# Two attentions and two expert layers on one core: gates, sums and reloads moved in among the last expert blocks

## What was changed

Six things are changed together.

- Gates: `gates_dve` is cut into 12 parts. They run one at a time, after the outputs of block 20 and of blocks 24 to 34; ACT takes the exponential ahead of block 24.
- Rows of nothing later: the first 28 blocks (20 and one for each expert) hold all that belongs to batches 0 to 3. SP, ahead of loading block 37, waits for the sends of blocks 24 to 27 and loads the returned rows of batches 0 to 3. The region ends are padded ahead of blocks 16 to 19 and no longer 12 to 15.
- Sums: DVE combines batch 0 after blocks 35 and 36; in the second expert phase also batch 1 after blocks 37 and 38. Batches 4 to 7 are loaded in the second attention by ACT, after the step ahead of the first one, and at the end by SP after all sends.
- Next rows: the statistics of batch 0 of the second attention are taken after block 36, POOL scales them ahead of the sends of block 37, and the normalised rows, their turning and their halves follow the last block on each engine.
- In the last step of the last batch of each attention DVE makes the low halves of the units of kinds 0 and 2, two in four, with a semaphore of their own.
- The last batch's output products start ahead of the turning of blocks 0 and 1, which now follow the second and the third of four; DVE takes the homes of block 2 later.

```diff
--- before.py
+++ after.py
@@ -30,6 +30,7 @@
 
 PIECE = 512
 PIECES = 6
+LAST_LOW = (0, 2)
 FIRST_WEIGHTS = 2
 
 LOADS = 6
@@ -90,6 +91,10 @@
     def casts(self, unit):
 
         return sum(u % NT in self.cast_on_dve for u in range(unit + 1))
+
+    def last_low(self, st, unit):
+
+        return st.is_last_batch() and st.g == STEPS - 1 and unit % NT in LAST_LOW
 
     def lows(self, on_dve, unit):
 
@@ -185,7 +190,7 @@
             self.cast = new(f"{phase}_cast")
         if a.low_on_dve:
             self.low_dve = new(f"{phase}_low_dve")
-        self.low_pool = new(f"{phase}_low_pool")
+        self.low_pool, self.low_last = new(f"{phase}_low_pool"), new(f"{phase}_low_last")
 
         self.mixed, self.recip, self.normed = (new(f"{phase}_{n}") for n in ("mixed", "recip", "normed"))
 
@@ -353,7 +358,12 @@
     par = st.g % 2
     h, kc = divmod(u, NT)
     on_dve = kc in a.low_on_dve
-    wait(pe, s.low_dve if on_dve else s.low_pool, st.count(a.lows(on_dve, UNITS - 1), a.lows(on_dve, u)))
+    if a.last_low(st, u):
+        pe.wait_ge(s.low_last, sum(a.last_low(st, v) for v in range(u + 1)))
+    elif st.is_last_batch() and st.g == STEPS - 1:
+        pe.wait_ge(s.low_pool, st.count(UNITS, sum(not a.last_low(st, v) for v in range(u + 1))))
+    else:
+        wait(pe, s.low_dve if on_dve else s.low_pool, st.count(a.lows(on_dve, UNITS - 1), a.lows(on_dve, u)))
     if kc == 0:
         wait(pe, s.normed, st.count(GROUP, h - 1))
     if u == 0:
@@ -437,7 +447,8 @@
 
 
 def attention_pe(pe, m, a, s):
-    pe_turn_x(pe, m, s, 0)
+    if a.name == "a":
+        pe_turn_x(pe, m, s, 0)
 
     def ends(last):
         wait(pe, s.v_free, last.count(a.values, a.values))
@@ -571,7 +582,14 @@
         for p in range(2):
             act_keep_y(act, m, s, last, p)
 
-    every_step(act, lambda st, **k: act_step(act, m, a, s, st, **k), ends)
+    def step(st, **k):
+        act_step(act, m, a, s, st, **k)
+        if a.name == "b" and (st.b, st.g) == (-1, STEPS - 1):
+            wait_all_sent(act, s.before)
+            for b in range(BACK, B):
+                load_back(act, m, s.before, b)
+
+    every_step(act, step, ends)
 
 
 def pieces():
@@ -677,7 +695,7 @@
     else:
         wait(eng, s.exped, st.count(UNITS, u + 1))
     eng.tensor_tensor(m.pl[:, r, q0:T], m.pf[:, r, q0:T], m.ph[:, r, q0:T], ALU.subtract)\
-        .then_inc(s.low_dve if kc in a.low_on_dve else s.low_pool, 1)
+        .then_inc(s.low_last if a.last_low(st, u) else s.low_dve if kc in a.low_on_dve else s.low_pool, 1)
 
 
 def dve_norm(dve, m, s, st, h):
@@ -755,7 +773,7 @@
                 at, there = (st, ahead) if ahead < UNITS else (n, ahead - UNITS)
                 if there % NT in a.cast_on_dve:
                     dve_cast(dve, m, a, s, at, there)
-                if there % NT in a.low_on_dve:
+                if there % NT in a.low_on_dve or a.last_low(at, there):
                     low_half(dve, m, a, s, at, there)
             elif task == "WA" and main and st.g == 0 and not st.is_first():
                 dve_add_output(dve, m, s, st.b - 1)
@@ -825,7 +843,7 @@
             x = target(a, task, n, n2, prep, queries)
             if task == "R" and (main if ahead < UNITS else prep):
                 at, there = (st, ahead) if ahead < UNITS else (n, ahead - UNITS)
-                if there % NT not in a.low_on_dve:
+                if there % NT not in a.low_on_dve and not a.last_low(at, there):
                     low_half(pool, m, a, s, at, there)
             elif task[0] == "L" and x is not None:
                 pool_split_low(pool, m, a, s, x, int(task[1]))
@@ -845,7 +863,8 @@
 
 
 def attention_pool(pool, m, a, s, g):
-    pool_scale_next(pool, m, s, 0)
+    if a.name == "a":
+        pool_scale_next(pool, m, s, 0)
     pool.wait_ge(s.scaled, 3)
     pool.memset(m.keys[HD:HD + 1, :, 1, :, :], -1.0).then_inc(s.ones_set, 1)
     pool.wait_ge(s.ones_set, 1)
@@ -1305,25 +1324,34 @@
     act.activation(m.logit[:, :, :], m.logit[:, :, :], ACT.Exp).then_inc(s.r.exped, 1)
 
 
-def gates_dve(dve, m, s):
+def gates_dve(dve, m, s, part):
 
     all_ = [P, TILES, EXPERTS]
     over = lambda v: v.unsqueeze(2).to_broadcast(all_)
-    link = linker(dve, s, REST_STEPS[2] + 7)
-
     gate, total = m.logit[:, :, :], m.gate_sum[:, :]
-    dve.tensor_tensor(gate, gate, over(m.best[:, 0, :]), ALU.subtract).then_inc(s.gate_logit, 1)
-    dve.wait_ge(s.r.exped, s.turn + 1)
-    link(dve.tensor_reduce(total, gate, AX.X, ALU.add))
-    link(dve.reciprocal(total, total))
-    link(dve.tensor_tensor(gate, gate, over(total), ALU.mult))
-    for k, one in enumerate((m.one1, m.one2)):
+    link = linker(dve, s, REST_STEPS[2] + 6 + part)
+    if part == 0:
+        dve.tensor_tensor(gate, gate, over(m.best[:, 0, :]), ALU.subtract).then_inc(s.gate_logit, 1)
+    elif part == 1:
+        dve.wait_ge(s.r.exped, s.turn + 1)
+        link(dve.tensor_reduce(total, gate, AX.X, ALU.add))
+    elif part == 3:
+        link(dve.tensor_tensor(gate, gate, over(total), ALU.mult))
+    elif part in (4, 6):
+        one = m.one1 if part == 4 else m.one2
         link(dve.tensor_tensor(one[:, :, :], gate, one[:, :, :], ALU.mult))
-        link(dve.tensor_reduce(m.gate[:, k, :], one[:, :, :], AX.X, ALU.add))
-    link(dve.tensor_tensor(total, m.gate[:, 0, :], m.gate[:, 1, :], ALU.add))
-    link(dve.tensor_scalar(total, total, GATE_FLOOR, None, ALU.max))
-    link(dve.reciprocal(total, total))
-    link(dve.tensor_tensor(m.gate[:, :, :], m.gate[:, :, :], total.unsqueeze(1).to_broadcast([P, TOP, TILES]), ALU.mult))
+    elif part in (5, 7):
+        k = part // 2 - 2
+        link(dve.tensor_reduce(m.gate[:, k, :], (m.one1, m.one2)[k][:, :, :], AX.X, ALU.add))
+    elif part == 8:
+        link(dve.tensor_tensor(total, m.gate[:, 0, :], m.gate[:, 1, :], ALU.add))
+    elif part == 9:
+        link(dve.tensor_scalar(total, total, GATE_FLOOR, None, ALU.max))
+    elif part in (2, 10):
+        link(dve.reciprocal(total, total))
+    else:
+        link(dve.tensor_tensor(m.gate[:, :, :], m.gate[:, :, :], total.unsqueeze(1).to_broadcast([P, TOP, TILES]),
+                               ALU.mult))
 
 
 GATED = REST_STEPS[2] + 7 + 11
@@ -1340,12 +1368,16 @@
 
 
 
-ROWS_AT, PADS_AT = 8, range(12, 16)
+ROWS_AT, PADS_AT = 8, range(FULL - 4, FULL)
 TURN_AT, LOGITS_AT, PLACES_AT = 3, 5, 7
 ROUTE_AT = {3: ("rK",), 4: ("rA", "rB"), 5: ("rC", "rD"), 6: ("rE", "rF")}
 REST_AT = (7, 8, 9)
 SCALE_AT, LOW_AT, SEND_AT, SENDS = 0, 1, 7, 2
 NORM_AT = 1
+
+BACK_AT, BACK = 37, MIDDLE + 1
+GATES_AT, EXP_AT = (20, *range(24, 35)), 24
+COMBINE_AT, SEE_AT, SCALE_X_AT = range(35, 39), 36, 37
 
 
 def blocks_sp(sp, m, s, a, at):
@@ -1368,6 +1400,12 @@
             sp.wait_ge(s.blocks.padded, (s.turn + 1) * (16 * EXPERTS))
             sp.wait_ge(s.r.scattered, (s.turn + 1) * (16 * TILES * TOP))
             sp.wait_ge(s.table, 3)
+        if block == BACK_AT:
+
+            for done in range(FULL + EXPERTS - UNROLL, FULL + EXPERTS):
+                wait_sent(sp, s, done)
+            for b in range(BACK):
+                load_back(sp, m, s, b)
         slot = sp.value_load(m.expert[0:1, 1, block:block + 1], min_val=0, max_val=SLOTS - BLOCK)
 
         wait(sp, s.blocks.in_kept, s.first + block - UNROLL + 1)
@@ -1448,7 +1486,7 @@
     return eng.value_load(m.expert[0:1, 0, block:block + 1], min_val=0, max_val=EXPERTS - 1)
 
 
-def blocks_pe(pe, m, s, a, at):
+def blocks_pe(pe, m, s, a, at, then):
     pe.wait_ge(s.table, 1)
     experts = {}
 
@@ -1458,10 +1496,10 @@
 
 
     pe.wait_ge(at.y_kept, Step(B - 1, STEPS - 1).count(2, 2))
-    block_turn(pe, m, s, 0)
-    block_turn(pe, m, s, 1)
     for t in range(NT):
         pe_output(pe, m, a, at, B - 1, t)
+        if t in (1, 2):
+            block_turn(pe, m, s, t - 1)
     up(0)
     up(1)
 
@@ -1480,15 +1518,19 @@
         if block + 2 < BLOCKS:
             up(block + 2)
         block_down(pe, m, s, block, block % UNROLL, experts.pop(block))
-
-
-def blocks_act(act, m, s, at):
+    if then is not None:
+        pe_turn_x(pe, m, then, 0)
+
+
+def blocks_act(act, m, s, at, then):
     act.wait_ge(s.table, 1)
     for block in range(BLOCKS):
         j = block % UNROLL
         if block == NORM_AT:
             route_rows_normed(act, m, at, B - 1)
             route_high(act, m, at, B - 1)
+        if block == EXP_AT:
+            gates_act(act, m, s)
         e = expert_of(act, m, s, block)
         act.wait_ge(s.blocks.up, s.first + block + 1)
 
@@ -1504,9 +1546,11 @@
             wait(act, s.blocks.gelu, (s.first + block) * 2 + (half + 1))
             act.activation(m.gh[:, j, 2 * half:2 * half + 2, :], m.gf[:, j % 2, 2 * half:2 * half + 2, :], ACT.Copy)\
                .then_inc(s.blocks.high, 1)
-
-
-def blocks_dve(dve, m, s, at):
+    if then is not None:
+        act_start(act, m, then)
+
+
+def blocks_dve(dve, m, s, at, then):
     dve.wait_ge(s.table, 1)
 
     def take_homes(block):
@@ -1546,14 +1590,14 @@
```

(58 more changed lines are left out.)

## What the kernel has to compute

```python
x = L0_attn_a_x                                    # (8, 512, 128) float32
x = x + attn_a(layernorm(x))                       # 16 heads of 64, 4 key heads, rotary, causal
x = x + moe(layernorm(x))
x = x + attn_b(layernorm(x))                       # 16 heads of 64, not causal
x = x + moe(layernorm(x))

def moe_forward(x, Wg, bg, W1, b1, W2, b2):        # 8 experts, 128 -> 512 -> 128, the best 2 of each token
    gates = softmax(x @ Wg + bg)
    mask = one_hot(top_k(gates, 2)).sum(axis=-2)
    g = gates * mask
    g = g / maximum(sum(abs(g)), 1e-12)
    h = gelu(einsum('btd,edh->bteh', x, W1) + b1)
    eo = einsum('bteh,ehd->bted', h, W2) + b2
    return einsum('bte,btd->btd', g, eo)           # each token: the gated sum over its experts
```

## The kernel as it stood

| | |
|---|---|
| median of 3 runs | 1949.61 us (1949.04 to 1956.69) |
| the profiled execution's own time | 1956.65 us |
| its span in the trace | 1954.7 us |
| PE busy | 1710.6 us (88%) |
| DVE busy | 1564.0 us (80%) |
| POOL busy | 1473.4 us (75%) |
| ACT busy | 1408.8 us (72%) |

### Profiler output for the unedited kernel

The page is one execution under the profiler, slowest core; times in us unless marked ns, Lnnn a source line. Parts: engine busy times, 40 slices in busy tenths (PEclk is TensorE's granted clock), DMA queues, the critical chain, the costliest instruction groups (busy, mean ns, idle before and its releaser), DMA issues.

```text
span 1954.7 us, 57334 instructions
## 1 busy us (share of the span) xinstructions
PE 1710.6 (88%) x20768; PEld 1222.1 (63%) x20768; DVE 1564.0 (80%) x3535; ACT 1408.8 (72%) x3157; POOL 1473.4 (75%) x1599
## 2 busy tenths in 40 slices
PE   5889999898989896796699999999999999986892
PEld 2566667676766675685255666666666666655792
DVE  5888887879787875686699797979797979795887
ACT  3776776767776773686488787878787878784692
POOL 4777978888888875576377788888888888883773
PEclk9999999999999998998799999999999999997996
DMA  5421212122221221333422222323232323211435
GB/s 165 112 82 48 58 47 61 49 55 58 52 60 49 61 53 29 83 99 94 115 67 67 70 76 66 80 59 82 61 79 67 78 65 77 72 44 32 113 94 154
DMA packets 167315, 143.27 MB, mean 73 GB/s; under 512 B 24000, under 2 KB 157888, under 8 KB 166912
## 3 DMA queue, kind: packets, MB, share of 16 engines
q1 hardware_dynamic: 149840, 114.34, 22.9%
q0 software_dynamic: 9088, 18.70, 3.0%
q10 hardware_dynamic: 8112, 6.58, 1.2%
HBM read 30.12 MB, written 23.15 MB: 27 GB/s over the span
## 4 chain that ended last, share of the span: by engine, by line
PE 42%; POOL 20%; DVE 16%; issue 8%; ACT 8%; DMA 3%; SPq 2%; ACTq 1%; DVEq 0%; POOLq 0%
POOL pl L679 7%; PE pj L389 6%; POOL returned L1583 6%; PE st L343 5%; PE mx L285 5%; PE st L344 5%; DVE maxes L740 4%; PE pv L367 3%; PE pv L370 2%; PE pv L372 2%; DVE ph L667 2%; DVE x L1617 2%; PE pj L245 2%; POOL slots_in L1080 2%; PE pj L247 2%
## 5 line engine op out<-in xcount | busy, mean ns | idle before, releaser
L679 POOL TENSOR_TENSOR pl<-pf,ph 128x512 f16<-128x512 f32 (+3 forms) x1024 | 979.9, 981 | 256.1 <-ACT ph L464 170.1
L462 ACT ACTIVATE pf<-st 128x512 f32<-128x512 f32 (+3 forms) x1024 | 529.1, 517 | 224.1 <-PE st L347 139.5
L740 DVE TENSOR_REDUCE maxes<-mx 128x1 f16<-128x512 f32 (+3 forms) x1024 | 567.6, 583 | 48.1 <-PE mx L288 44.0
L464 ACT ACTIVATE ph<-st 128x512 f16<-128x512 f32 (+3 forms) x896 | 454.9, 508 | 0.0
L367 PE MATMUL pv<-vb,ph 128*128 128x66 f16 x3328 | 411.8, 194 | 41.3 <-POOL pl L679 38.7
L367 PEld LDWEIGHTS pv<-vb,ph 128*128 128x128 f16 x3328 | 313.2, 97 | 162.9 <-POOL pl L679 88.5
L370 PE MATMUL pv<-vb,ph 128*128 128x64 f16 x3328 | 410.9, 194 | 0.0
L372 PE MATMUL pv<-vb,pl 128*128 128x66 f16 x3328 | 409.0, 192 | 0.0
L343 PE MATMUL st<-turned,kt 128*128 128x512 f16 (+3 forms) x1024 | 350.2, 342 | 21.6 <-ACT ph L464 15.8
L285 PE MATMUL mx<-kt,turned 128*128 128x512 f16 (+3 forms) x1024 | 341.5, 343 | 14.4 <-DVE maxes L740 12.9
L344 PE MATMUL st<-turned,kt 65*128 65x512 f16 (+3 forms) x1024 | 351.9, 344 | 0.0
(11 more groups left out here) (222 smaller groups left out, 3856.1 us busy)
## 6 DMA issues: line engine op xcount, KB each, us to landing
turned<-halves SPq DMA_DIRECT2D x256, 128.0 KB, 2.4
kt<-halves SPq DMA_DIRECT2D x480, 64.0 KB, 2.0
turned<-halves SPq DMA_DIRECT2D x256, 64.0 KB, 2.1
halves<-slots_in SPq DMA_DIRECT2D x78, 129.0 KB
rope<-in_w_dram SPq DMA_DIRECT2D x16, 256.0 KB, 3.2
send<-send SPq DMA_DIRECT2D x16, 256.0 KB, 2.7
yt<-returned SPq DMA_DIRECT2D x12, 256.0 KB, 5.0
returned<-ob,to POOLq DMA_INDIRECT x156
```

Of the source, the lines that this page charges most:

```text
L462: last = act.activation(m.pf[:, r, q0:T], m.st[:, u % 2, q0:T], ACT.Exp, scale=HD ** -0.5)
L464: last = act.activation(m.ph[:, r, q0:T], m.st[:, u % 2, q0:T], ACT.Exp, scale=HD ** -0.5)
L679: eng.tensor_tensor(m.pl[:, r, q0:T], m.pf[:, r, q0:T], m.ph[:, r, q0:T], ALU.subtract)\
L740: dve.tensor_reduce(m.maxes[:, h // 2, qt, h % 2:h % 2 + 1], m.mx[:, k % 2, 0:(qt + 1) * P if a.causal else T], AX.X, ALU.max).then_inc(s. ...
```

## Measured

Faster: a run takes 1.6% less time than it did.

| | before | after |
|---|---|---|
| median | 1950.74 us (1949.04 to 1956.69) | 1921.56 us (1915.92 to 1922.17) |
| ratio, 95% interval | | 0.9839 (0.9810 to 0.9867) |
| profiled execution's own time | 1956.65 us | 1921.17 us |
| its span | 1954.7 us | 1919.4 us |

The kernel is 29 us faster by the medians, 31 us by the ratio, which compares the means.

The account below looks back on a forecast made before the run. PE was taken to bound the blocks, with the change acting mostly where PE stands still or has finished. The terms -15 +3 -6 -7 +3 gave -22 us, so 1928 us, range 1914 to 1941.

Parts of the forecast that it names:

- The seam: Between first experts and second attention: turning at about 919 instead of 935, 15 us gained, less 3 for reloads and contention.
- The entry: Entry to the blocks, twice: output products started ahead of the first turning use PE's idle gap, about 3 us gained each.
- The shared low halves: Last step of attention: sharing relieves POOL but loads DVE, already 9.62 of 10 us busy; nothing was counted.
- The tail: Last 15 us, DMA 0.92 busy: four of eight reloads, 2 MB, leave it, 8 us at 249 GB/s; 7 gained.
- The blocks: Inside the blocks: DVE's free 0.4 us per block about covers a gate step, then sums; 3 us lost over both turns.
- The strongest way to end slower: Reloads ahead of blocks 37 and 38, 1 us stalls in the last fifteen blocks: 30 us lost, about 1955; slower 0.04.

## Review

### Why the prediction came out right, and which of its terms were off

The forecast was 1928 us, 22 us less, within 1914 to 1941; the kernel was measured at 1921.56, 29 us less (ratio 0.9839, 0.9810 to 0.9867). It reasoned that PE bounds the blocks and that the change acts where PE stands still or has finished. That reasoning held; several of its sizes did not, and one part was missing.

The engines: PE multiplies, DVE works on vectors, ACT applies functions and issues some transfers, POOL scatters rows, SP issues the loads. A stage below is the time between the same two instructions in the traces before and after.

The main cause, outright: PE's idle time on both sides of the expert blocks is filled. The larger part lies at their entry and early in them. A kernel with only the entry parts (output products first, shared low halves, later padding) took 1936.56 us, ratio 0.9907 (0.9887 to 0.9927), which is 18 of the 31 us by ratio. In it the time from an attention's last kept y (ACT's copy of the attention's turned result) to the first block's output fell from 28.96 and 27.28 us to 21.99 and 22.05, and from block 8 to block 12 from 20.78 and 18.84 to 16.34 and 16.57. The smaller part is the work that stood behind the last expert block, with PE idle, and now runs among the last blocks. Against the kernel with only the entry parts, the moved gates, sums, reloads and next rows shorten the stage from the last block to the turned rows by 21.5 us and the end by 11.9, and 17.9 are paid back in late blocks and in the next attention's first steps: 15.4 us by the stages, 15.0 by the medians, 13 by the ratios.

Point by point:

- **The seam: -15 and +3 were forecast.** From the last block's output to the turned rows the stage fell from 23.81 to 3.53 us, 20.3. The reading that the turning follows POOL's scaling was right: POOL scales at 902.90, ahead of its last four sends, and PE turns at 906.55. It was forecast to turn about when POOL's last send ends, and turned 3.7 us before that (910.23). What is given back was mis-sized by a factor of three: 8.9 us (57.47 to 66.39 from the turned rows to the first kept y of the next attention), not 3. The cause is shown. ACT issued eight transfers of 256 KB in a row and did no other work for 7.18 us; with the same eight spread over a step the stage took 58.89 us instead of 66.39. Contention in memory, to which the forecast gave a part, has little left: the 7.5 us between those two are ACT's 7.18 and 0.3 more. The last 1.4 us above the kernel before are a table load of 1.28 us on ACT, which the forecast did not have: the gates' exponential no longer stands last in the expert phase, so the next attention loads the exponential's table itself. The Trainium skill, "DMA: Bandwidth & Descriptors", section "Issuing engines are not separate DMA queues", says the time a sequencer takes to initiate a DMA is usually small beside the DMA. One alone agrees with it (at most 0.40 us for 256 KB that took 2.7 to 4.6 us to land); eight in a row, 8.15 us on ACT where each took 4.0 to 7.8 us to land, do not.
- **The entry: -6 was forecast, for the order of the output products alone.** The stages from the last y to the first output fell by 6.4 and 4.3 us, 10.7 together. The idle time was there, as read from PE's 4.01 busy of 10 us, and larger than was counted: it also held the turning of blocks 0 and 1 and DVE's copies between them. In the kernel without shared low halves the new order brought the two stages from 28.96 and 27.28 us to 21.99 and 22.20.
- **The shared low halves: 0 was forecast, because DVE was busy 9.62 of 10 us.** With POOL alone making them, the last two steps of the second attention took 40.68 us and with sharing 38.21, so 2.5 us were gained there, and 0.1 in the first attention's. DVE's 9.62 us were not all work: one operation on 8 columns took 3.96 us there in the kernel before, and the same one 0.17 us in the first attention; in the changed kernel DVE is busy 8.17 of 10 us in the same part of the step, with the low halves on top. That POOL's operations held it up is likely, as it ended at 1762.31 and three subtractions of POOL in a row at 1762.28, but was not tried by itself. At the entry of the first experts, sharing gives 3.5 us without the new order (25.43 us where neither has 28.96) and nothing that shows with it (22.55, and 21.99 with the order alone). Whether it pays on the whole stays open: without it the median was 1930.23 us, 8.7 above the changed kernel's, over four executions from 1919.7 to 1936.66, and no stage of the fastest, which was profiled, is longer by more than the 2.5.
- **The padding: not in the sum at all.** This is the step that failed. It stood in the change as one constant. With it put back alone the kernel took 1931.17 us (ratio 0.9879, 0.9857 to 0.9901) and the stretch from block 8 to block 12 went from 16.5 to 22.3 and from 16.6 to 20.1 us: 9.3 us. Against the kernel before, the stretch fell by 4.3 and 2.2, 6.5 us. SP stops there at the first padding, ahead of block 12's load, until DVE has the last batch's counts: 12.8 us in the kernel before, 12.7 with the padding put back.
- **The tail: -7 was forecast, 10.6 measured** (33.74 to 23.13 us). The two megabytes that leave it were read rightly: 8 us at the 249 GB/s of the kernel before. The other 2.4 us are that SP starts the last reloads 6.5 us after the last block's output, where it was 8.9, as POOL's last send ends 5.1 us after that output and no longer 7.6. The moved gates are no part of that: DVE had computed them by 1926.4, while POOL was sending until 1928.6.
- **The blocks: +3 was forecast, +10.8 measured** (5.15 and 5.66, from block 12 to block 38). The gate steps cost almost nothing: from block 24 to block 33, nine blocks, it took 25.86 and 26.06 us in the two phases where it had taken 25.68 in both, so DVE's 0.4 us of slack in a block did cover a step, as forecast. The exponential costs 1.7 us each time, for two table loads of 1.28 us on ACT and a 0.42 us instruction in the path of block 24's GELU. The Trainium skill, "ScalarE: Activation LUTs", section "What ACT_TABLE_LOAD costs", gives 1.28 us for the load and 1.38 for the drain; the trace agrees on the load, and an estimate by that page for two switches, 5.3 us, is three times what the blocks lost. Most of the rest is lost from block 33 to block 38, 3.0 and 3.6 us, where sums and statistics hold up the low halves that PE waits for (one block of 4.33 us around block 36) and the reloads hold up a block load.
- **The strongest way to end slower** was 2 MB of reloads ahead of the loads of blocks 37 and 38. It is real, and smaller than was priced. In ten such stretches of five kernels block 34 came 3.6 to 9.5 us behind block 33, and 2.85 us with the reloads issued behind the last load. In the changed kernel's own profile it cost 0.7 and 1.7 us. Gate steps and table loads did not stall each of the last fifteen blocks by 1 us, as that case supposed: nine blocks together lost 0.2 and 0.4 us, and the exponential 1.7 once in each phase.

So it was in part luck that the total came near, by terms that were off and partly cancelled: each gain that was named came out larger than counted, the padding was missing, and the payback in the second attention and in the blocks was three times as large as counted or more.

What stays open: why the stretch of block 34 ranges so widely with the same code. Two parts of it can be read. PE stood still for 0.5 to 3.6 us, mostly for a block load; and in the four longest of the ten (6.5 to 9.5 us) the granted clock fell to 0.50 behind the wait and PE's products took twice as long for about 3 to 7 us, while it stayed at 1.00 in the six shorter (3.6 to 6.0 us). Why the load comes so differently late is not shown, nor why the clock fell behind a wait of 1.27 us in one and held behind one of 2.34 us in another. The start of the reloads behind block 27's output, which depends on the landing of POOL's sends, goes with it in the first expert phase's extremes (8.7 us late and 9.5 us between the blocks, against 6.0 and 3.6), but a start 5.96 us late also went with 6.5. It was not separated from the traffic of the sends.

### What to carry to other kernels

When work is moved out of a seam, ask what each mover's queue does meanwhile: here ACT did nothing else for 7.18 us while it issued eight transfers of 256 KB in a row, and a block load behind eight more in SP's queue made PE wait; spread over a step, or put behind the last load, neither wait showed. Ask too which table ACT has when it gets there: one exponential moved forward cost a table load in the phase behind. Two parts that fill the same idle time don't add (at the first entry 3.5 and 7.0 us apart, 6.4 together), so price them together. And read every constant of a diff: a wait in a loading queue, moved by four blocks, was worth 9.3 us here, nearly as much as the two entries together (10.7).

### What the runs showed of the hardware that was not expected

- Eight transfers of 256 KB issued in a row held ACT for 8.15 us, six of them (938.40 to 945.60) at 1.2 us on average; issued one at a time they took 0.37 to 0.40 us each.
- Two ACT table loads of 1.28 us and a 0.42 us activation, 3.0 us of ACT time in a row, cost the chain of blocks only 1.7 us.
- Of the output products of the second attention, which start right behind a stretch with PE partly idle (busy 1.95 of the 3 us before 1751, at a granted clock of 0.50), the first 32 took 6.69 us at a mean granted clock of 0.55 and the next 16 took 1.84 at 1.00: 0.21 and 0.115 us each. They start 0.75 us behind the last kept y, where in the kernel before they started 7.0 us behind it, so the kernel gained all the same.
- A short wait of PE can cost nearly its length again. With the second attention's reloads spread out, PE stood 3.4 us for a block load and its granted clock was 0.50 from 892 to about 897 us; the stretch lost 6.6 us. Behind a wait of 2.86 us for DVE it fell in the kernel with the early reloads behind the last block load (the last block 2.59 us behind the one before it) and held at 1.00 behind 2.69 us in the changed kernel (1.35 us).
